# A fused attention and feed-forward layer: one down unit in the last inner tile, the forms of two sets a step earlier, and wide weights split in another order

## The diff under test

The two-fold loads and splits of the wide weights change in order and place: the blocks of a group of four are split in the order 0, 3, 1, 2 (`PREP_ORDER`), the two of an odd tile are split by ScalarE ahead of the copy of product 6 and not at the tile's end, and the group's loads are issued in the even tile before. From the second pair on, the third last down unit of half A moves into inner tile 15, two of its parts after product 2 and two after product 5, and with it the issue of the last unit's weight load. In the wide turn ScalarE splits the last hidden tile ahead of `gate_b_silu`, and the hidden tile 2 of half B ahead of some forms. The mixed forms of the second and third set are made up to one step earlier, and VectorE's low parts of half B come after them. In the last pair the recurrence's last item, a store and a load move by some steps. Context lines are cut.

```diff
@@ -53,6 +53,7 @@
 LATER_A += [("w2", j) for j in range(FT - 3, FT)]
+LATER_SPREAD_AT[FT - 1] = len(LATER_A) - 3
 WO_MADE_AT, LATER_WO_MADE_AT = (0, 4, 7, 9), (4, 6, 8, 10)
@@ -135,7 +136,7 @@
 FIRST_UP_WKV |= first_stages(5, (36, 37, 39, 40, 42, 43, 45, 46))
-LAST_DOWN_WKV = {1: ((7, 4),), 2: ((7, 5), (7, 8)), 3: ((7, 6),), 4: ((7, 7),)}
+LAST_DOWN_WKV = {3: ((7, 4),), 4: ((7, 5), (7, 8)), 5: ((7, 6),), 6: ((7, 7),)}
 FIRST_DOWN_WKV = {2: ((6, 0), (6, 1)), 5: ((6, 3), (6, 4)), 6: ((6, 5),), 7: ((6, 6),),
@@ -156,17 +157,18 @@
 MIXED_IN = {0: 0, 1: 2, 3: 6, 5: 4}
-WIDE_PREV_AT = {2: (0, 1), 3: (2, 3), 4: (4, 5), 5: (6, 7)}
-WIDE_MIX_AT = {3: (0, 1), 4: (2, 3), 5: (4, 5), 6: (6, 7)}
+WIDE_PREV_AT = {2: (0, 1), 3: (2, 3, 4, 5), 4: (6, 7)}
+WIDE_MIX_AT = {3: (0, 1), 4: (2, 3, 4, 5), 5: (6, 7)}
 WIDE_HIGH_AT = {4: (0,), 5: (1,), 6: (2, 3), 7: (4, 5), 8: (6,)}
-WIDE_MADE_AT = {6: (0, 1), 7: (2,)}
-WIDE_LOW_AT = {4: (0,), 5: (1,), 7: (2, 3), 8: (4, 5), 9: (6,)}
+WIDE_MADE_AT = {5: (0, 1), 6: (2,)}
+WIDE_LOW_AT = {4: (0,), 5: (1,), 6: (2, 3), 7: (4, 5), 8: (6,)}
 FIRST_SET_HIGH_AT, FIRST_SET_LOW_AT = {1: (5, 6)}, {1: (4, 5), 2: (6,)}
...
 PREP_FROM = 1
+PREP_ORDER = (0, 3, 1, 2)
 QUARTERS = [4, 12]
@@ -404,12 +406,11 @@
-            jj, i = divmod(unit, 4)
-            return {0: raw[0], 1: raw[2], 2: raw[3], 3: raw[1][:, C // 2:]}[i]
+            return {0: raw[0], 1: raw[2], 2: raw[3], 3: raw[1][:, C // 2:]}[PREP_ORDER[unit % 4]]
...
-            wide = slice(0, C // 2 if unit % 4 == 3 else C)
+            wide = slice(0, C // 2 if PREP_ORDER[unit % 4] == 3 else C)
             return prepared[unit % 2][:, :, wide]
@@ -654,7 +655,8 @@
                 if jj:
-                    sp.wait_ge(prep_lo, 4 * jj)
+                    sp.wait_ge(prep_lo, 4 * jj - 2)
+                    sp.wait_ge(prep_sum, 4 * jj)
                 else:
@@ -664,7 +666,8 @@
                 place = prep_place(unit).bitcast(f32)
-                to = u_split[4 * FT + unit][:, 0:C if unit % 4 == 3 else 2 * C].rearrange("p (a c) -> p a c", a=2)
+                jj, i = unit // 4, PREP_ORDER[unit % 4]
+                to = u_split[4 * (FT + jj) + i][:, 0:C if i == 3 else 2 * C].rearrange("p (a c) -> p a c", a=2)
                 sp.dma_start(to, place).then_inc(prep_stored[unit % 2], 16)
@@ -673,8 +676,8 @@
                     store_prep(2 * step)
                     store_prep(2 * step + 1)
-                if (j - PREP_FROM) % 2 == 0 and 0 <= j - PREP_FROM < 2 * WIDE_UNITS:
-                    load_prep((j - PREP_FROM) // 2)
+                if j % 2 == 0 and j < 2 * WIDE_UNITS:
+                    load_prep(j // 2)
             def first_half(s, j):
@@ -738,13 +741,11 @@
                     store_att_b(s, 1)
-                if is_last(s) and n == 5:
+                if is_last(s) and n == 9:
                     store_att_b(s, 3)
...
                 if is_last(s):
-                    if n == 0:
-                        load_down_a(s, ND - 1)
                     if n < 2:
@@ -767,13 +768,12 @@
                     store_att_b(s, 3)
-                if n == 10:
+                if n == (7 if is_last(s) else 10):
                     load_residual(s, 1)
...
                 if m == 0:
-                    load_down_a(s, ND - 1)
                     store_hidden_b(s, FT - 1)
@@ -1198,21 +1198,13 @@
                 i = (SPREAD_AT if is_first(s) else LATER_SPREAD_AT).get(j)
                 extra = (EXTRA_AT if is_first(s) else LATER_EXTRA_AT).get(j)
-                product(s, j, 1)
-                product(s, j, 2)
-                if i is not None:
-                    down_a(s, i, (0,))
-                product(s, j, 6)
-                product(s, j, 5)
-                if i is not None:
-                    down_a(s, i, (1,))
-                product(s, j, 7)
-                product(s, j, 3)
-                if i is not None:
-                    down_a(s, i, (2,))
-                product(s, j, 4)
-                if i is not None:
-                    down_a(s, i, (3,))
+                after = {2: (0,), 5: (1,), 3: (2,), 4: (3,)}
+                if not is_first(s) and j == FT - 1:
+                    after = {2: (0, 1), 5: (2, 3)}
+                for piece in PIECES:
+                    product(s, j, piece)
+                    if i is not None and piece in after:
+                        down_a(s, i, after[piece])
                 if extra is not None:
                     down_a(s, extra, range(TT))
@@ -1286,8 +1278,6 @@
                     up_step(s, j)
-                if not is_first(s):
-                    down_a(s, ND - 3, range(TT))
                 down_a(s, ND - 2, range(TT))
@@ -1487,6 +1477,9 @@
                 if ended is not None:
                     exponential(s, ended, 0)
+                if s == 1 and j % 2 == 1 and 0 <= j - PREP_FROM < 2 * WIDE_UNITS:
+                    prep_high(2 * (j - PREP_FROM))
+                    prep_high(2 * (j - PREP_FROM) + 1)
                 if j >= 2:
                     wait(act, hb_full, s, j - 1)
@@ -1516,13 +1509,13 @@
                 if not first and j in UP_RECTIFY_AT:
                     rectified(s, UP_RECTIFY_AT[j])
-                if s == 1 and 0 <= j - PREP_FROM < 2 * WIDE_UNITS:
+                if s == 1 and j % 2 == 0 and 0 <= j - PREP_FROM < 2 * WIDE_UNITS:
                     prep_high(2 * (j - PREP_FROM))
                     prep_high(2 * (j - PREP_FROM) + 1)
             def prep_high(unit):
-                jj, i = divmod(unit, 4)
-                if i in (0, 3):
+                jj = unit // 4
+                if unit % 4 < 2:
                     act.wait_ge(prep_loaded, 32 * (jj + 1))
                 else:
@@ -1617,8 +1610,8 @@
                 set_previous(s + 1, 0, 1)
+                hidden_a_hi(s, ND - 1)
                 gate_b_silu(s, FT - 1)
-                hidden_a_hi(s, ND - 1)
                 set_previous(s + 1, 0, 2)
@@ -1628,9 +1621,9 @@
                 hidden_b_hi(s, 1)
+                hidden_b_hi(s, 2)
                 set_high(s + 1, 0, 2)
                 set_high(s + 1, 0, 3)
-                hidden_b_hi(s, 2)
                 set_high(s + 1, 0, 4)
@@ -2246,10 +2239,10 @@
                 form_made(r, 0, 0)
+                hidden_b_lo(s, 2)
                 form_made(r, 0, 1)
...
                 set_low(r, 0, 2)
-                hidden_b_lo(s, 2)
                 set_low(r, 0, 3)
@@ -2258,8 +2251,6 @@
                 wide_sums(s, 2 * m - 1)
-                for i in WIDE_B_AT.get(m, ()):
-                    hidden_b_lo(s, i)
                 for q in (1, 2):
@@ -2268,6 +2259,8 @@
                     form_made(r, SETS, i)
+                for i in WIDE_B_AT.get(m, ()):
+                    hidden_b_lo(s, i)
                 for k in FIRST_SET_LOW_AT.get(m, ()):
```

## The computation

```python
x = layernorm(x)                                   # xn; the raw x is kept for the residual
shifted = pad(xn, one step back in time)
xr, xk, xv = (mu * xn + (1 - mu) * shifted for mu in (mu_r, mu_k, mu_v))
r, k, v = xr @ Wr.T, xk @ Wk.T, xv @ Wv.T          # 512 x 512 each
att = (sigmoid(r) * wkv(k, v, w, u)) @ Wo.T        # wkv: a running recurrence over the 2048 steps
hidden = silu(xn @ W1.T) * (xn @ W3.T)             # 2048 hidden columns
ffn = walsh_hadamard(hidden) @ W2.T                # the transform is folded into W2
out = x + att + ffn
```

## The kernel as it stood

| | before |
|---|---|
| median of 3 runs | 2706.76 us (2704.29 to 2709.41) |
| the profiled execution's own time | 2703.27 us |
| its span | 2701.4 us |
| TensorE matmuls, busy | 2627.9 us, 97% |
| VectorE, busy | 2231.7 us, 83% |
| ScalarE, busy | 1566.0 us, 58% |
| GpSimd, busy | 293.2 us, 11% |
| mean granted TensorE clock | 0.994 |
| loads and stores | 258 GB/s in the mean |

### Profiler output for the unedited kernel

How to read it: one execution, slowest core, us unless ns; L and a number is a source line. 1 busy time by engine, 2 the same in 40 slices (tenths; PEclk the granted TensorE clock), 3 DMA queues, 4 the chain that set the end, 5 groups by cost and what they waited for, 6 DMA issues and landing times.

```text
span 2701.4 us, 34162 instructions
## 1 busy us (share of the span) xinstructions
PE 2627.9 (97%) x11400; PEld 2142.7 (79%) x11400; DVE 2231.7 (83%) x2858; ACT 1566.0 (58%) x2306; POOL 293.2 (11%) x228
## 2 busy tenths in 40 slices
PE   8999999999999999999999999999999999999998
PEld 5677778778788878888788887888878888788887
DVE  7878978788879888798878989788887988878773
ACT  6766564556565555665656555565566655565551
POOL 3488800231000000000000000000000000000000
PEclk9999999999999999999999999999999999999999
DMA  7788786899768777687776867778776777766676
GB/s 270 272 313 270 280 284 229 313 311 307 246 235 285 241 256 255 223 272 255 232 265 250 277 225 242 267 249 269 229 248 242 280 254 230 254 231 235 224 243 244
DMA packets 250906, 696.24 MB, mean 258 GB/s; under 512 B 32496, under 2 KB 34032, under 8 KB 250224
## 3 DMA queue, kind: packets, MB, share of 16 engines
q1 hardware_dynamic: 250736, 694.06, 75.0%
HBM read 569.65 MB, written 124.31 MB: 257 GB/s over the span
## 4 chain that ended last, share of the span: by engine, by line
PE 82%; DVE 4%; DMA 4%; ACT 4%; issue 3%; POOL 2%; SPq 0%; ACTq 0%; DVEq 0%
PE gamma L1154 15%; PE gamma L1157 15%; PE gamma L1156 15%; PE acc L1164 9%; PE acc L1166 9%; PE acc L1165 9%; PE alpha L1154 2%; PE alpha L1157 2%; PE alpha L1156 2%; ACT xs_high L1565 2%; DMA vring<-d_split 2%; PE gamma L1238 1%; DMA spilled<-step 1%; PE gamma L1239 1%; PE gamma L1240 1%
## 5 line engine op out<-in xcount | busy, mean ns | idle before, releaser
L1154 PE MATMUL gamma<-xs_high,wring 128*128 128x512 f32 x1640 | 643.6, 392 | 23.5 <-ACT step L1368 10.8
L1157 PE MATMUL gamma<-xs_low,wring 128*128 128x512 f32 x1640 | 640.4, 390 | 0.0
L1156 PE MATMUL gamma<-xs_high,wring 128*128 128x512 f32 x1640 | 639.8, 390 | 0.0
L1368 ACT ACTIVATE step<-gamma 128x512 f32<-128x512 f32 x512 | 305.7, 597 | 554.0 <-PE gamma L1157 527.7
L1164 PE MATMUL acc<-vring,hid 128*128 128x512 f32 x1232 | 483.1, 392 | 25.9 <-DMA vring<-d_split 19.1
L1165 PE MATMUL acc<-vring,hid 128*128 128x512 f32 x1232 | 481.5, 391 | 0.0
L1166 PE MATMUL acc<-vring,hid 128*128 128x512 f32 x1232 | 481.3, 391 | 0.0
L1154 PEld LDWEIGHTS gamma<-xs_high,wring 128*128 128x128 f32 x1640 | 308.8, 188 | 102.1 <-issue 28.8
L1157 PEld LDWEIGHTS gamma<-xs_low,wring 128*128 128x128 f32 x1640 | 308.7, 188 | 65.4
L1156 PEld LDWEIGHTS gamma<-xs_high,wring 128*128 128x128 f32 x1640 | 309.0, 188 | 62.7
L1164 PEld LDWEIGHTS acc<-vring,hid 128*128 128x128 f32 x1232 | 232.3, 189 | 81.3 <-issue 23.8
(11 more groups left out here) (210 smaller groups left out, 4708.1 us busy)
## 6 DMA issues: line engine op xcount, KB each, us to landing
wring<-u_split SPq DMA_DIRECT2D x444, 512.0 KB, 4.5
vring<-d_split SPq DMA_DIRECT2D x288, 512.0 KB, 4.0
raw<-spilled SPq DMA_DIRECT2D x160, 256.0 KB, 4.3
wlast<-u_split SPq DMA_DIRECT2D x148, 256.0 KB, 3.8
spilled<-step SPq DMA_DIRECT2D x128, 256.0 KB, 5.1
u_split<-wring SPq DMA_DIRECT2D x48, 512.0 KB, 4.1
res<-x SPq DMA_DIRECT2D x16, 1024.0 KB, 7.9
out<-res SPq DMA_DIRECT2D x15, 1024.0 KB, 6.8
```

The lines of the kernel that those rows point to most:

```text
L1154: pe.matmul(to[:, :], w[:, 0, col], high, start=fresh and kt == 0, stop=False, skip_group_check=True)
L1156: pe.matmul(to[:, :], w[:, 1, col], high, start=False, stop=False, skip_group_check=True)
L1157: last = pe.matmul(to[:, :], w[:, 0, col], low, start=False, stop=kt == 1, skip_group_check=True)
L1368: act.activation(to, of[:, :], ACT.Copy).then_inc(u_copied, 1)
```

## Forecast, written ahead of the run

The prediction took TensorE, busy 97% of the span, to bound the kernel. It summed 2706.8 + 28 - 5.4 - 3 = 2726.4 us and, allowing for slow restarts and longer landings, said 2730 us, range 2715 to 2745.

## Timing with the edit

Change in run time: +1.4%.

| | before | after |
|---|---|---|
| median of the runs timed together | 2705.53 us (2702.26 to 2709.41) | 2742.19 us (2740.41 to 2743.53) |
| span of the profiled execution | 2701.4 us | 2739.7 us |
| TensorE matmuls, busy | 2627.9 us | 2640.2 us |
| mean granted TensorE clock | 0.994 | 0.986 |

The change makes the kernel slower: the ratio is 1.0135, with a 95% interval from 1.0117 to 1.0152, or 36.7 us by the medians. The instructions are the same in number and kind (11,400 matmuls in both traces), and the same 696.24 MB are moved.

What follows compares the result with a forecast made beforehand.

Steps and rivals of the forecast that it cites:

- That the splits would hold up the copy: Second pair's odd tiles: the copy of product 6 waits behind splits waiting for stores; 4.7 us in six tiles, 28 us.
- That TensorE might restart slowly after each stop: TensorE after each stop: a possible slow restart, given no size, named with longer landings when saying 2730 us.
- That the two waits for such copies in even tiles, 5.4 us, would go: Second pair's even tiles: loads come a tile early, so the 5.4 us of waits on copies go.
- That the moved down unit would leave the weight waits nearly whole: Six wide turns: last unit's load stays behind one waiting for product 4; 13.1 us of waits stay nearly whole.
- 3 us of gain forecast: Turns and last pair: the earlier hidden tile takes some 2 of 3.0 us, the last pair gains about 1 us.
- The sum: Whole kernel: 2706.8 + 28 - 5.4 - 3 = 2726.4 us, said as 2730 us.
- The way to the other side: Whole kernel: stores land before copies are due, 5.4 and 13.1 us of waits go, giving 2688 us; chance of faster 0.06.

## Afterwards

### Why the prediction was right, and where its sizes were off

The measured outcome, 36.7 us more, has one main cause: in the second pair's odd tiles two ScalarE splits were moved ahead of the copy of product 6, where they wait for stores to land (in five tiles those of the tile before, in the first an output store), and TensorE waits for the copy. That costs 43 us, and the rest of the change gives back about 6. With just these two splits put back at the tile's end, and all else of the change kept, the kernel took 2698.85 us, 0.24% under the kernel before; with the part on the wide weights alone it took 2747.47 us. The trace shows six waits of 35.7 us for that copy, which shrink to one of 0.7 us when the splits stand at the end.

- **That the splits would hold up the copy** was right in mechanism and in number, six stops in the six odd tiles. The forecast of 4.7 us a stop was low: it assumed that a store lands in 6.2 us, and the stores' median was 7.8 us, within the 4.7 to 10.2 us that the trace of before had shown. The six stops measured 35.7 us against a forecast 28. The step that missed is the landing: it was set below the median of before, 7.2 us, on the guess of less traffic beside the stores. The two stores of tile 3 that the forecast started from had landed in 7.4 and 7.6 us in the trace of before; with 7.5 in place of 6.2 the same sum gives 6.0 us a stop and 36 us.
- **That TensorE might restart slowly after each stop** was named, but had no term in the sum beyond the 3.6 us of rounding to 2730. It was worth 1.7 us in the one stop read out row by row, and the pair's matmuls were busy 11.8 us longer. The trace of before had a case of it: after its stop of 3.67 us at 494.25 the matmuls started 0.43 us apart until 496.94. At such a stop the granted clock fell, 0.83 in the mean of 20 us around it, and the matmuls started 0.43 us apart in place of 0.23, the 1.2 and the 2.4 GHz level. The page "TensorE: Matmul & The Clock Gate" of the Trainium skill, in its Part 1, describes a gate with just these two levels that idleness closes and activity opens; by that rule, the trace agrees.
- **That the two waits for such copies in even tiles, 5.4 us, would go** was right: all six such waits of the kernel after lie in odd tiles, and with the early loads and late splits 0.7 us is left on that copy.
- **That the moved down unit would leave the weight waits nearly whole** was right in kind, since the load still stood behind one that waits for product 4. But the waits for down weights did not stay the same: from 670 us on they grew from 15.2 to 24.8 us, though the load moved almost with TensorE, 2.4 of 2.7 us at the turn read out. What grew was its landing, from 4.4 to 5.8 us there, now that it goes out right behind another load. That the place of the load makes the waits is shown by issuing it before the one that stands waiting: in a kernel with the splits back at the tile's end, 29.7 us became 6.5. How much of the growth belongs to the change is less sure, as the kernel with only the part on the wide weights, and so with unchanged turns, had 20.0 us. The other waits of the turns and the last pair, the forms included, fell by more than forecast, from 14.0 to 2.8 us. The sum of both, 3 us of gain forecast, measured 0.14% when this part ran alone, 4 us by the ratio and 2 us by the medians. That the sum came out so near is luck: two terms were off, by 9.6 us one way and by about 8 us the other, and mostly cancelled.
- **The sum**, 2726.4 us and with a margin 2730, was 16 and 12 us under the measured 2742.19, which lies near the upper end of the range, 2745. For the second pair it had 28 - 5.4 = 22.6 us, and the pair measured 39.0 more: 7.7 us of longer stops and 11.8 us of slower matmuls were missing, and other waits of the pair fell by 2.8 us more than the 5.4 forecast (13.2 us of waits before; after, 5.0 us beside the six).
- **The way to the other side**, in which stores land before the copies are due, did not come about: before the change the copy in tile 3 ran at 509.55, 1.2 us after the first store was issued at 508.34, and in the kernel after no store of a block landed in under 5.2 us.

On the order of work: "PSUM — Partial Sum Buffer" of the Trainium skill, section "Engine vs sequencer instructions", calls ScalarE's queue strict FIFO. The trace agrees: in tile 3 ScalarE sat idle for 6.37 us ahead of a split, from 509.1 to 515.5, while product 6, which the copy behind it takes, had ended at 509.6.

### What to carry to other kernels

An instruction that waits for a store belongs behind the last instruction of its engine that TensorE needs soon, even if it is small: here two splits of together about 1 us, in six tiles, cost 43 us by their place. Before moving one forward, read from the trace when its last releaser lands, and count with the median landing and a slow restart for each stop. And when TensorE is made to arrive earlier, look at what stands before its loads in the queue, and not only at how far they move: SyncE, which issues in order, held a load back for the one in front of it, and issuing it first gained 11.6 us.

### What the hardware showed that was not expected

- The slow restart is large beside the stops: after a stop of 6.14 us eight matmuls took 3.49 us in place of 1.82, and in the pair with the six stops the matmuls were busy 11.8 us longer. In the kernel before, a stop of 1.85 us at the fourth pair's turn left the granted clock at 1.00 over 20 us; after a stop of 3.62 us at the same turn in the kernel after, it was 0.91.
- The stores of the wide blocks, 256 or 512 KB each, were no quicker with less traffic beside them: their median from issue to landing was 7.2 us before and 7.8 after, though the transfers' share in the stretch from 480 to 690 us fell from 0.91 to 0.73. With the splits put back at the tile's end the share was 0.91 again and the median 7.3 us. The traces do not show why.
